# A transformer block with routed experts: nine shared tiles first, with the routing of two token groups in pieces between their passes

### Which function is being tuned?

```python
mod = (_silu(L0_c) @ L0_wmod).reshape(L0_c.shape[0], 6, 1, -1)
sa, ca, ga, sb, cb, gb = (mod[:, 0], ..., mod[:, 5])
h = _layernorm(x) * (1 + ca) + sa
x = x + ga * attention(h, w_qkv, b_qkv, w_out, b_out)        # causal
h = _layernorm(x) * (1 + cb) + sb
x = x + gb * ffn(h)

# ffn
scores = softmax(x @ gate_w.T)                       # 64 experts
topk_w, topk_idx = top_k(scores, 6)
pos = place of a token within its expert             # dropped from 128 on
buf[expert, pos] = x
d = (silu(buf @ w_gate) * (buf @ w_up)) @ w_down     # F = 352 for each expert
y = sum of topk_w * d over the token's six experts
y = y + (silu(x @ sh_gate.T) * (x @ sh_up.T)) @ sh_down.T
```

### What was edited?

Nine shared tiles stand first in place of four, so five are spread between the experts. `stage_after` ends with the logits of group 2; the remaining pieces of groups 2 and 3 run after single passes of the first shared tiles, on PE (`WITH_PASS`), ACT and DVE (`after_pass`). The places are cut into `count` and `place`. Rows of shared tiles come by plain transfers from `h2_rows`, without an index; `slot_tok` holds the experts' columns alone. There are six row buffers in place of four, and POOL issues `scatter(2)` and `scatter(3)` before its items 2 and 4. The pieces beside the last attention step run two units later, the shared weights are split earlier in `stage_after`, and the tiles' places in memory are laid out anew.

```diff
-        XB = 4
+        XB = 6
...
-        FIRST, LAST = 4, 2
+        FIRST, LAST = 9, 2
...
         for n in range(4):
-            BESIDE[8 + n] = ("op", 0, n)
-            BESIDE[12 + n] = ("ty", 0, n)
-            BESIDE[16 + n] = ("op", 1, n)
-            BESIDE[21 + n] = ("th", 0, n)
-            BESIDE[26 + n] = ("ty", 1, n)
-        BESIDE[25] = ("lg", 0, 0)
+            BESIDE[10 + n] = ("op", 0, n)
+            BESIDE[14 + n] = ("ty", 0, n)
+            BESIDE[18 + n] = ("op", 1, n)
+            BESIDE[23 + n] = ("th", 0, n)
+            BESIDE[28 + n] = ("ty", 1, n)
+        BESIDE[27] = ("lg", 0, 0)
...
-                 *four("op", 3), *four("th", 2), *four("ty", 3), ("lg", 2, 0), ("pos", 2, 0), *four("th", 3),
-                 ("lg", 3, 0), ("pos", 3, 0)]
+                 *four("op", 3), *four("th", 2), *four("ty", 3), ("lg", 2, 0)]
+        WITH_PASS = {2: [("pos", 2, 0)], 4: four("th", 3), 5: [("lg", 3, 0)], 9: [("pos", 3, 0)]}
...
+            kind, n = item(m)
+            if kind == "shared":
+                pool.dma_start(xe[m % XB][:, :], h2_rows[:, n, :]).then_inc(xe_in[m % XB], 16)
+                return
             pool.indirect_dma_start(
                 out=xe[m % XB][:, :], out_offset=None, in_=h2_dram,
...
-                for it in range(NGRP - 1):
-                    scatter(it)
+                scatter(0)
                 pool.wait_ge(h2_out[0], 16)
+                pool.wait_ge(h2_out[1], 16)
                 pool.wait_ge(o_stored[1], DSTART + 16 * NG)
-                pool.wait_ge(tok_ready, 1)
                 for m in range(XB):
                     gather(pool, m)
-                scatter(NGRP - 1)
+                scatter(1)
                 for it in range(NGRP):
-                    pool.wait_ge(h2_out[it], 16)
                     pool.wait_ge(out_base[it], 16)
 
                 for m in range(NI):
-                    if m >= FIRST:
+                    if m == 2:
+                        scatter(2)
+                    elif m == 4:
+                        scatter(3)
+                    if m < FIRST - XB:
+                        pool.wait_ge(h2_out[(m + XB) // GT], 16)
+                        gather(pool, m + XB)
+                    elif m == XB:
+                        pool.wait_ge(h2_out[NGRP - 1], 16)
+                        pool.wait_ge(tok_ready, 1)
+                        for ahead in range(FIRST, m + XB + 1):
+                            gather(pool, ahead)
+                    elif m > XB:
                         gather(pool, m + XB)
                     wait_alone(pool, d_out, m + 1)
...
 # PE, in the loop over the passes
                     half(n, 1)
                     down(n - 1)
+                    for key in WITH_PASS.get(n, ()):
+                        piece(key)
...
 # ACT, stage_after
                     exp_logits(1)
+                    round_shared(0)
                     for j in range(KD):
                         keep_y(2, j)
-                    round_shared(0)
-                    keep_y(3, 0)
-                    keep_y(3, 1)
+                    round_shared(1)
                     deviation(2)
-                    keep_y(3, 2)
-                    keep_y(3, 3)
+                    for j in range(KD):
+                        keep_y(3, j)
                     for k in range(KD):
                         keep_h(2, k)
-                    round_shared(1)
                     deviation(3)
                     exp_logits(2)
-                    for k in range(KD):
-                        keep_h(3, k)
-                    exp_logits(3)
+
+                def after_pass(n):
+
+                    if n == 4:
+                        for k in range(KD):
+                            keep_h(3, k)
+                    elif n == 6:
+                        exp_logits(3)
...
-                act.wait_ge(dest_ready, NGRP)
-                act.wait_ge(h2_out[NGRP - 1], 16)
                 keep_rows(0)
...
 # DVE, stage_after
                 def stage_after():
+                    add(1, GT - 1)
+                    pick(0, [3, 4])
                     for t in range(GT):
                         normalize(1, t)
+                    count(0)
                     place(0)
                     pick(1)
+                    rest_of_shared(0)
+                    count(1)
                     place(1)
                     for t in range(GT):
                         add(2, t)
-                    rest_of_shared(0)
                     for t in range(GT):
                         normalize(2, t)
+                    rest_of_shared(1)
                     for t in range(GT):
                         add(3, t)
-                    pick(2)
-                    for t in range(GT):
-                        normalize(3, t)
-                    rest_of_shared(1)
-                    place(2)
-                    pick(3)
-                    place(3)
-                    nc.vector.tensor_copy(slot_tok[:, E:NI], tile_tok[:, :]).then_inc(tok_ready, 1)
+                    pick(2, [0])
+
+                def after_pass(n):
+
+                    if n == 0:
+                        pick(2, [1, 2])
+                    elif n == 1:
+                        pick(2, [3, 4])
+                    elif n == 2:
+                        normalize(3, 0)
+                        normalize(3, 1)
+                    elif n == 3:
+                        normalize(3, 2)
+                        normalize(3, 3)
+                    elif n == 4:
+                        count(2)
+                    elif n == 5:
+                        place(2)
+                    elif n == 6:
+                        pick(3, [0])
+                    elif n == 7:
+                        pick(3, [1, 2])
+                    elif n == 8:
+                        pick(3, [3, 4])
+                    elif n == 9:
+                        count(3)
+                    elif n == 10:
+                        place(3)
```

More of the change, by code:

```diff
@@ L589, in build @@
         shared_item = [m for m in range(NI) if item(m)[0] == "shared"]
-        def column(m):
-            kind, n = item(m)
-            return E + n if kind == "shared" else n
         def shared_before(m):
             return sum(item(i)[0] == "shared" for i in range(m))
-        wbuf = [at(o * KB, f"wbuf{u}", [P, WORDS]) for u, o in enumerate((94, 0, 17))]
+        wbuf = [at(o * KB, f"wbuf{u}", [P, WORDS]) for u, o in enumerate((94, 24, 41))]
         sh_parts = [[at((111 + 34 * q + 17 * n) * KB, f"sh_{'hilo'[2 * n:2 * n + 2]}{q}", [P, WORDS], F32R)
                      for n in range(2)] for q in range(HALVES)]
-        xe = [at((179 + 2 * u) * KB, f"xe{u}", [P, D]) for u in range(XB)]
-        slots = at(187 * KB, "slots", [P, E, 2])
-        slot_tok = at(187 * KB + 512, "slot_tok", [P, NI], U32)
+        xe = [at(o * KB, f"xe{u}", [P, D]) for u, o in enumerate((179, 181, 183, 185, 187, 92))]
+        slots = at(189 * KB, "slots", [P, E, 2])
+        slot_tok = at(189 * KB + 512, "slot_tok", [P, E], U32)
         def gu_of(buf):
@@ L660, in build @@
         AFTER = [("pos", 0, 0), *four("th", 1), ("lg", 1, 0), *four("op", 2), ("pos", 1, 0), *four("ty", 2),
-                 *four("op", 3), *four("th", 2), *four("ty", 3), ("lg", 2, 0), ("pos", 2, 0), *four("th", 3),
-                 ("lg", 3, 0), ("pos", 3, 0)]
+                 *four("op", 3), *four("th", 2), *four("ty", 3), ("lg", 2, 0)]
+        WITH_PASS = {2: [("pos", 2, 0)], 4: four("th", 3), 5: [("lg", 3, 0)], 9: [("pos", 3, 0)]}
         AFTER_BANKS = (7, 4, 5)
         bank_of, one_before, in_bank = {}, {}, {}
-        for n, key in enumerate([BESIDE[u] for u in sorted(BESIDE)] + AFTER):
+        for n, key in enumerate([BESIDE[u] for u in sorted(BESIDE)] + AFTER +
+                                 [key for n in sorted(WITH_PASS) for key in WITH_PASS[n]]):
             bank_of[key] = P_BANK if n < len(BESIDE) else AFTER_BANKS[(n - len(BESIDE)) % len(AFTER_BANKS)]
@@ L726, in gather @@
                 wait_alone(pool, xt_mm, m - XB + 1)
+            kind, n = item(m)
+            if kind == "shared":
+                pool.dma_start(xe[m % XB][:, :], h2_rows[:, n, :]).then_inc(xe_in[m % XB], 16)
+                return
             pool.indirect_dma_start(
                 out=xe[m % XB][:, :], out_offset=None, in_=h2_dram,
-                in_offset=bass.IndirectOffsetOnAxis(ap=slot_tok[:, column(m):column(m) + 1], axis=0),
+                in_offset=bass.IndirectOffsetOnAxis(ap=slot_tok[:, n:n + 1], axis=0),
                 bounds_check=TD - 1, oob_is_err=True).then_inc(xe_in[m % XB], 16)
-        words4 = AB * D + B * D + 2 * KD * P + 4 * F + B * E
-        carve = Arena(at(34 * KB, "arena4", [P, words4]), words4).carve
+        words4 = AB * D + 4 * F
+        carve = Arena(at(0, "arena4", [P, words4]), words4).carve
         dsc = [carve([P, D]) for _ in range(AB)]
-        part_sum = [carve([P, D]) for _ in range(B)]
-        w_row = carve([P, B, E])
```

(47 more changed lines are left out.)

### What did one profiled run look like?

How to read it: one execution, slowest core, us unless ns; L and a number is a source line. 1 busy time by engine, 2 the same in 40 slices (tenths; PEclk the granted TensorE clock), 3 DMA queues, 4 the chain that set the end, 5 groups by cost and what they waited for, 6 DMA issues and landing times.

```text
span 1543.1 us, 25455 instructions
## 1 busy us (share of the span) xinstructions
PE 1374.5 (89%) x8884; PEld 964.5 (63%) x8884; DVE 834.0 (54%) x1669; ACT 597.9 (39%) x1313; POOL 375.7 (24%) x332
## 2 busy tenths in 40 slices
PE   6879989998999979967319999999999999999997
PEld 3446555665656554653319777767677677776776
DVE  5337555664756555667742364455554545555462
ACT  2246556564756654523201233232332323323331
POOL 0110101001010100027376223323233332333331
PEclk9989999999999999969659999999999999999999
DMA  7443414142331440152440598898988979898862
GB/s 300 106 101 76 113 28 110 45 101 58 90 93 46 110 154 28 56 207 74 149 140 16 161 319 241 242 312 245 319 246 246 330 237 334 250 277 284 248 161 28
DMA packets 83432, 257.88 MB, mean 167 GB/s; under 512 B 14176, under 2 KB 14560, under 8 KB 73952
## 3 DMA queue, kind: packets, MB, share of 16 engines
q1 hardware_dynamic: 61840, 212.77, 42.2%
q0 software_dynamic: 21456, 43.35, 13.3%
HBM read 186.99 MB, written 33.98 MB: 143 GB/s over the span
## 4 chain that ended last, share of the span: by engine, by line
PE 63%; DMA 14%; DVE 8%; issue 6%; ACT 2%; POOL 2%; SPq 1%; POOLq 0%; DVEq 0%; ACTq 0%
PE psum L958 10%; PE psum L1124 10%; PE psum L1164 9%; PE psum L1129 8%; DMA out<-arena,slot_tok 7%; PE psum L985 7%; DMA xe<-h_dram,slot_tok 5%; PE psum L973 5%; PE psum L998 5%; PE psum L1042 3%; PE psum L1113 2%; PE psum L1143 1%; SPq L559 1%; PE psum L975 1%; POOL slot_dram L895 1%
## 5 line engine op out<-in xcount | busy, mean ns | idle before, releaser
L1124 PE MATMUL psum<-wbuf,arena 128*128 128x352 f32 x1024 | 325.1, 460 | 0.0
L1349 DVE TENSOR_REDUCE arena2b<-psum 128x1 f32<-128x128 f32 (+7 forms) x256 | 192.0, 753 | 177.7 <-PE psum L975 175.3
L1124 PEld LDWEIGHTS psum<-wbuf,arena 128*128 128x128 f32 x1024 | 189.9, 191 | 87.7 <-issue 1.0
L1200 ACT ACTIVATE arena2b<-psum,arena2b 128x128 f32<-128x128 f32 (+7 forms) x256 | 189.7, 742 | 127.2 <-DVE arena2b L1349 122.3
L1324 ACT ACTIVATE arena<-psum 128x352 f32<-128x352 f32 x96 | 44.5, 463 | 464.6 <-PE psum L1124 314.8
L1574 DVE TENSOR_TENSOR guT_lo<-psum,guT_hi 128x256 fp32r<-128x256 f32 x192 | 59.3, 350 | 296.6 <-ACT guT_hi L1314 296.6
L958 PE MATMUL psum<-hT,wg 128*128 128x512 f32 x384 | 186.3, 614 | 9.6 <-PEq L187 7.7
L923 POOL DMA_INDIRECT out<-arena,slot_tok x64 | 106.8, 1669 | 360.9 <-DMA out<-arena,slot_tok 235.7
L985 PE MATMUL psum<-ident,arena2b 128*128 128x128 f32 x1152 | 174.7, 278 | 8.0 <-DVE arena2b L535 6.3
L973 PE MATMUL psum<-ks,qs 128*128 128x512 f32 (+3 forms) x384 | 151.8, 454 | 17.1 <-DMA ks<-arena2a 7.2
L895 POOL DMA_INDIRECT slot_dram<-entry,dest_u x96 | 98.2, 1023 | 209.8 <-DVEq L103 181.2
(11 more groups left out here) (160 smaller groups left out, 2155.4 us busy)
## 6 DMA issues: line engine op xcount, KB each, us to landing
wbuf<-wgu SPq DMA_DIRECT2D x64, 1408.0 KB, 7.3
wbuf<-wd SPq DMA_DIRECT2D x64, 512.0 KB, 8.3
qs<-arena2a SPq DMA_DIRECT2D x124, 128.0 KB, 2.4
ks<-arena2a SPq DMA_DIRECT2D x124, 128.0 KB, 2.4
wbuf<-wd SPq DMA_DIRECT2D x64, 192.0 KB, 10.4
arena<-wmod SPq DMA_DIRECT2D x6, 1024.0 KB, 12.4
xs<-x SPq DMA_DIRECT2D x2, 2048.0 KB, 13.8
oT_dram<-arena2b SPq DMA_DIRECT2D x8, 512.0 KB, 3.1
```

The source lines that it names most:

```text
L1124: last = nc.tensor.matmul(psum[:, 2 + up, 0:F], xeT[m % 2][:, k, :], gu_of(wbuf[e % WB])[:, k, cols], start=(k == 0), stop=(k == KD - 1))
L1200: nc.scalar.activation(prob[:, n % 4, 0:w], s_bank(n)[:, 0:w], ACT.Exp, bias=low[:, i % 2, h:h + 1], scale=-1.0, accum_out=den[:, i % 2, h ...
L1349: nc.vector.tensor_reduce(low[:, i % 2, h:h + 1], s_bank(n)[:, 0:(i + 1) * P], AX_X, ALU.min)\
```

### How long did it take before?

| | |
|---|---|
| Time, median of 3 runs | 1546.93 us (1544.41 to 1551.76) |
| Profiled execution, its own time | 1545.16 us |
| Its span in the profile | 1543.1 us |
| PE busy | 1374.5 us (89%) |
| DVE busy | 834.0 us (54%) |
| ACT busy | 597.9 us (39%) |
| POOL busy | 375.7 us (24%) |
| Chain that ended last | PE 63%, DMA 14%, DVE 8%, issue 6% |
| HBM read and written | 186.99 MB and 33.98 MB |

### What did the forecast say?

Between attention and shared tiles, the router chain on DVE, then POOL's slot writes, was taken as the bound. 65 - 6 - 3 - 12 = 44, less 14, gives 30 us off 1546.9: 1517 us, between 1497 and 1537 us.

### What happened to the run time?

The edit saved 4.1% of the run time.

The changed kernel takes 1485.82 us (median of 4 runs, 1476.40 to 1491.31) against 1546.77 us: a ratio of 0.959 (95% interval 0.9549 to 0.9632), 61 us faster.

A forecast was written before the change was run, and what follows sets the result against it.

The forecast's parts named there:

- earlier start of the shared passes: First shared pass right behind the exponential of group 2's logits: 745 us in place of 809.73, 65 us earlier.
- losses among these passes: Among the shared passes, PE's added work 6 us, stalls 3 us, slot wait 12 us, leaving 44 of 65 us.
- net charge on the experts: Among the experts, PE waits more with half the gaps, two more row buffers give some back: 14 us charged.
- the worth of the two row buffers: Among the experts, two more row buffers give back some of the halved gaps' cost; no size of its own.
- The charge for halved gaps: Among experts with saturated transfers, five fewer shared tiles between them make PE wait more; counted within the 14 us.
- The wait for the slots: At pass 15, DVE wants the slots at about 859 us, gets them at about 872; PE charged 12 us.
- PE's other waits: Among the shared passes, DVE pieces of up to 5 us in passes of 6.5 us: about 3 us of stalls.
- the added work and the rest: Between the shared passes, PE takes over the turns and logits of group 3: about 6 us.
- The strongest way to the other side: Transfer-bound routed stretch gives all 65 us back, plus 12 us slot wait: about 1565 us; slower had chance 0.05.

### Why was the prediction wrong?

The forecast was 30 us of gain out of three terms: an earlier start of the shared passes (65 us), losses among these passes (21 us), and a net charge of 14 us on the experts, whose gaps are halved and whose row buffers grow from four to six. The measured gain is 61 us (1546.8 to 1485.8 us), 55 us in the profiled executions, which are the basis of the figures by stretch. By these, the 25 us between forecast and profile are 18 us on the experts and 9 us of earlier start, less 1 us among the shared passes; another 6 us lie between the profiled executions and the medians.

**The step that failed is the net charge on the experts, and in it the worth of the two row buffers.** The forecast took 14 us off there; the profile shows 4 us gained. It let the two buffers give back only some of what the missing gaps cost. Put into the kernel before alone, they take it from 1548.6 to 1518.1 us: 30 us. Taken out of the changed kernel, they cost 21.6 us (1507.4 us against 1485.8). The trace of the kernel before showed the mechanism, had I followed one wait. This is its chain of waits among the experts (start us, duration us, what):

```profile
1086.74 11.84 DMA out<-arena,slot_tok
...
1099.44 1.59 POOL out L923
1101.03 0.00 POOLq L103
1101.03 0.30 issue
1101.34 6.72 DMA xe<-h_dram,slot_tok
1108.06 0.05 issue
1108.10 0.66 PE psum L1113 x4
```

POOL issues the gather of a later item's rows right behind an add to `out`, and each add waits until the one before has landed (here 11.84 us). So the gather inherits the adds' delay, and PE waits for the rows. With buffers for two more items, a gather is issued two items earlier and has landed when PE comes. PE's waits for rows from the first expert to the end are these in the kernel before (us in total, times, longest us):

```profile
PE psum L1113 <- DMA xe<-h_dram,slot_tok: 22.1, 18, 2.4
```

With six buffers alone in the kernel before there is no such wait left, which is 22 of the 26 us that this stretch gets shorter. PE was busy 400 of the 400 us from 1000 to 1400 us, where with four it was busy 387 us, and the chain of waits from 880 to 1500 us ran almost wholly through PE:

```profile
by line: PE psum L1126 46.9%; PE psum L1166 28.6%; PE psum L1131 14.8%; PE psum L1115 5.1%; PE psum L1145 4.4%; issue 0.1%; DVE arena L1590 0.1%; ACT guT_hi L1316 0.1%; DVE guT_lo L1576 0.1%; ACT arena L1326 0.0%; ACTq L711 0.0%
```

I read the saturated transfers (337 GB/s, share 1.01) as the cause of PE's idle time. With six buffers they are as saturated (340 GB/s, share 1.02, from 940 to 980 us) and PE does not wait. So full transfers alone do not stop PE in this kernel; with four buffers the long adds reached it through the late gathers.

**The charge for halved gaps was of the right kind, and not too large: the missing gaps alone cost 11 to 22 us.** The stretch from the first expert to the end, less PE's work in it (7.59 us for an expert, 12.92 us for a shared tile), shows both causes apart:

| us above PE's work | Four buffers | Six buffers |
|---|---|---|
| Ten shared tiles between the experts | 40.4 (kernel before) | 14.1 |
| Five | 51.3 (routing hidden), 58.5 (not) | 36.4 (routing hidden), 32.1 (not) |
| None | - | 60.2 (routing hidden) |

Halving the gaps costs 11 to 18 us with four buffers and 18 to 22 us with six. The buffers give 26 us back with ten gaps, and 15 us with five and the routing hidden. So the net, for which I took 14 us off, is 40.4 to 36.4 us, 4 us in favour. With nine tiles first and nothing else, the kernel before took 1561.9 us, 13 us more.

**What bounds the experts has changed with it.** In the changed kernel the chain of waits from 880 to 1400 us runs through the adds, no longer through the gathers:

```profile
by line: DMA out<-arena,slot_tok 82.1%; issue 8.7%; DMA out<-arena 5.9%; PE psum L1133 1.5%; PE psum L1173 0.8%; POOLq L103 0.6%; POOLq L936 0.3%; POOLq L728 0.3%; DVE arena L1636 0.3%; DVE arena L1641 0.1%; ACT guT_hi L1328 0.1%; PE psum L
```

From one add's issue to the next it mostly takes 7.5 to 10 us in a run of experts, where PE needs 7.59 us for one. Here are three adds in a row (POOL's timeline: start, duration of the issue, instruction, idle time before and what ended it):

```profile
907.93 1.60 POOL L936 DMA_INDIRECT out<-arena,slot_tok  x1 [6.99 <-DMA out<-arena,slot_tok]
...
917.09 1.59 POOL L936 DMA_INDIRECT out<-arena,slot_tok  x1 [6.21 <-PE psum L1122]
...
925.77 1.59 POOL L936 DMA_INDIRECT out<-arena,slot_tok  x1 [5.57 <-DMA out<-arena,slot_tok]
```

PE runs ahead in the first experts and pays later: it is busy 160 of the 160 us from 900 to 1060 us, and 33.5 of the 40 us from 1380 to 1420 us. With all seven remaining shared tiles last and none as a gap, the kernel took 1514.4 us, 28.6 us more. The Trainium skill, "DMA: Bandwidth & Descriptors", Rules for kernel authors, says that an accumulating transfer reads its destination first and writes it later, so that another write landing in between is lost and one has to wait for the earlier transfer's semaphore. No run here shows such a loss; shortening the adds' chain by having two under way was not tried.

**The start of the shared passes was right in kind and 9 us short.** I put it at 745 us, 65 us earlier; it came at 736.2 us, 73.6 us earlier. The step from the end of the exponential of group 2's router logits to the first pass was forecast at 3 us and took 1.3 us. The exponential itself came 7.3 us earlier (741.8 to 734.5 us), which I had not counted. In the changed kernel the last matrix products of attention are done at about 657 us and not 670 us, and DVE begins to normalise group 1 at 664.6 us where it was 670.5 us. The pieces beside the last attention step, which run two units later, are the likely cause, but no run moved them alone; hiding the routing is not the cause, as the exponential is as early (735.1 us) with the routing put back ahead of the passes. Of the 73.6 us, the hidden routing is 44.4 us: with its pieces put back ahead of the passes, the first pass starts at 780.6 us. A little of the gain is the clock: from 740 to 800 us of the kernel before, with PE mostly waiting, the granted clock was 0.50 to 0.52 (the lower of its two levels, 1.2 GHz), and the first 36 products of the shared passes took 8.77 us; in the changed kernel it was 1.00 from 740 to 780 us, and they took 7.38 us. With the shared rows by plain transfers put early in POOL's queue of the kernel before, and nothing else, the first pass starts 17.3 us earlier, but the kernel gains only 4 to 5 us, as DVE then waits 11.4 us for the slots.

**The losses among the shared passes were right in sum (21 us forecast, 22.2 us measured).** The wait for the slots was to cost PE 12 us and cost it 12.2 us, though I had every time in it 14 to 19 us too late (the slots were wanted at 840.4 us and there at 856.3 us, forecast 859 and 872). That this size came out right was partly luck: from the forecast start at 745 us, 15 passes of 6.5 us and 9 us of other losses make 851 us and not 859 us, and the places were also known earlier than forecast, at 817.3 us and not 832 us. PE's other waits came to 5 us (3 us forecast), which leaves about 5 us for the added work and the rest (6 us forecast).

**The cause of the 61 us, then, is twofold.** Hiding the routing of groups 2 and 3 is worth 34 us: undone alone, the kernel takes 1520.3 us. The two row buffers are most of the rest: with them alone the kernel before takes 1518.1 us, 30 us less, and without them the changed kernel takes 21.6 us more. The times 1520.3 and 1518.1 us nearly meet, so the nine tiles, the plain row transfers and the new order together bring nothing that these runs can tell from zero (the nine tiles cost 13 us alone, the row transfers gain 4 to 5 us), but the nine tiles are what the routing hides behind. The strongest way to the other side, that the experts' transfers would give back all that shared tiles less between them had saved, did not come about: the last stretch got 68.6 us shorter. Its sum was off too: all 65 us given back and 12 us on top of 1546.9 us make 1559 us, not 1565 us.

The spans of the profiled executions add up in this order. Six buffers in the kernel before: 1543.1 to 1515.7 us, 27.4 us less. Then nine tiles first, plain row transfers and the new order, with the routing still ahead: 1517.8 us, 2.1 us more. There the first expert comes 15.9 us earlier than with five more shared tiles ahead of it alone (909.5 us against 860.8 and 64.6 us), and the stretch behind it loses 18.0 us (32.1 us above PE's work against 14.1 us). Then the routing hidden: 1487.8 us, 30.0 us less. The runs of the changed kernel also spread by 1% (1476.4 to 1491.3 us), and the profiled one is among its slower ones, which leaves some 6 us of the 61 that no stretch of the profile shows.

### What carries over to other kernels?

When a short wait for a load recurs, follow the load back to its issue before blaming bandwidth. If it stands in a queue behind a wait for something else, try a deeper look-ahead alone: here two more buffers took 22 us of such waits to none in one kernel, and 27 us to 15 us in the other. Work placed in the gaps of a serial chain (routing between matrix passes) pays by the idle time it fills, but ask what those gaps were worth where they stood: shared tiles taken from between the experts cost 11 to 22 us of what moving them made possible. When a change bundles several edits, price each in the sum, as the smallest of them (a buffer count) may carry half of the result.

### What was not expected of the hardware?

Transfers at a share of 1.01 to 1.02 (336 to 346 GB/s) can go together with a PE that is busy in all 40 of 40 us, and with six buffers in the kernel before PE stayed at 400 of 400 us at a mean of 276 to 307 GB/s in each hundred. Full transfer engines were no sign of a PE that waits. What went with them is a longer accumulating transfer: in the changed kernel the adds were issued 5.5 to 6 us apart once the weight loads had ended and PE had run ahead, and mostly 7.5 to 10 us apart beside the loads. These two adds come after the loads:

```profile
1440.56 1.60 POOL L936 DMA_INDIRECT out<-arena,slot_tok  x1 [3.43 <-DMA out<-arena,slot_tok]
1446.14 1.58 POOL L936 DMA_INDIRECT out<-arena,slot_tok  x1 [3.98 <-DMA out<-arena,slot_tok]
```
